# Sixteen gathers moved into the setup, and ScalarE fetching rows beside SyncE, in a two-layer graph network

**Profiler page.** One profiled execution on the slowest core, in us unless ns is written; L12 is line 12 of the kernel. 1 busy time (PEld: TensorE's weight loads), 2 busy tenths in 40 slices (PEclk: granted clock), 3 DMA queues, 4 the chain that ended last, 5 costly groups with the idle time before them and its releaser, 6 DMA issues. The chain is left out here.

```text
span 4230.4 us, 41991 instructions
## 1 busy us (share of the span) xinstructions
PE 2267.0 (54%) x6940; PEld 1196.1 (28%) x6940; DVE 2704.2 (64%) x4190; ACT 1722.0 (41%) x1956; POOL 3151.6 (74%) x3324
## 2 busy tenths in 40 slices
PE   4777777767777777676623333333333333333345
PEld 2434344434434444343611111111111111111123
DVE  6545544545554554454547778777787778877896
ACT  2222222222222222222225556655565556655572
POOL 5777777777777777777777777777777777777775
PEclk8656666666666566666556666665666656656666
DMA  5454454455445445444124444444444444444452
GB/s 180 153 171 161 148 174 163 149 164 173 148 159 178 148 156 181 149 155 148 55 82 157 153 169 170 160 153 157 169 164 160 146 169 169 160 157 152 162 179 85
DMA packets 194922, 654.37 MB, mean 155 GB/s; under 512 B 72994, under 2 KB 78169, under 8 KB 180188
## 3 DMA queue, kind: packets, MB, share of 16 engines
q10 hardware_dynamic: 69641, 476.37, 30.2%
q0 software_dynamic: 106080, 162.38, 15.6%
q1 hardware_dynamic: 18931, 12.95, 1.0%
HBM read 379.26 MB, written 272.16 MB: 154 GB/s over the span
## 5 line engine op out<-in xcount | busy, mean ns | idle before, releaser
L405 POOL DMA_INDIRECT h_src<-h_tab,sources x1582 | 1502.1, 950 | 507.1 <-issue 472.7
L956 POOL DMA_INDIRECT fetched<-tab,sources x1575 | 1488.6, 945 | 480.4 <-issue 480.1
L1256 PE MATMUL zb_ps<-fetched,ident 128*128 128x496 f32 (+7 forms) x440 | 407.9, 1018 | 1021.8 <-DMA fetched<-tab,sources 1021.8
L439 PE MATMUL hw<-w_twice,soft 128*128 128x128 f32 x1612 | 525.4, 425 | 548.2 <-DVE msg L630 544.2
L606 DVE TENSOR_SCALAR zc<-z,b1h 128x512 f32<-128x512 f32 x248 | 161.3, 650 | 862.5 <-PE z L424 860.8
L439 PEld LDWEIGHTS hw<-w_twice,soft 128*128 128x128 f32 x1612 | 381.5, 292 | 921.8 <-issue 894.0
L509 ACT ACTIVATE lg<-zc 128x512 f32<-128x512 f32 x248 | 136.3, 550 | 1203.7 <-DVE zc L606 1070.0
L1121 DVE TENSOR_TENSOR_SCAN units<-mask,zb_ps 128x512 f32<-128x512 f32 (+7 forms) x220 | 255.7, 1162 | 402.4 <-PE zb_ps L1256 386.5
L441 PE MATMUL hw<-w_twice,edge 128*128 128x128 f32 x1612 | 469.5, 390 | 0.0
L1249 PE MATMUL zb_ps<-units,ident 128*128 128x496 f32 (+7 forms) x440 | 314.1, 807 | 244.3 <-DVE pw_ps L1125 238.8
L998 ACT ACTIVATE wt<-wt 128x496 f32<-128x496 f32 (+7 forms) x220 | 131.2, 596 | 766.3 <-DVE wt L1124 761.5
(11 more groups left out here) (221 smaller groups left out, 3359.1 us busy)
## 6 DMA issues: line engine op xcount, KB each, us to landing
rbf<-in_rbf_t ACTq DMA_DIRECT2D x61, 1664.0 KB
s<-rows ACTq DMA_DIRECT2D x48, 1984.0 KB, 7.0
h_src<-h_tab SPq DMA_DIRECT2D x3840, 0.2 KB
fetched<-tab SPq DMA_DIRECT2D x3712, 0.5 KB
edge<-in_ef_t ACTq DMA_DIRECT2D x61, 832.0 KB, 7.6
s<-rows ACTq DMA_DIRECT2D x61, 832.0 KB, 4.6
v<-zeros ACTq DMA_DIRECT2D x61, 832.0 KB
vin<-v ACTq DMA_DIRECT2D x48, 992.0 KB
```

The source lines that it names most:

```text
L405: nc.gpsimd.indirect_dma_start(g[k % 2][:, t, :], None, d.h1_tab, bass.IndirectOffsetOnAxis(m.sources[:, edge_at:edge_at + 1], 0)).then_in ...
L439: nc.tensor.matmul(out[:, at:at + P], soft[k % 2][:, col:col + P], m.w2_twice[:, :], start=(r == 0), stop=False, skip_group_check=True)
L956: nc.gpsimd.indirect_dma_start(g[k % G2][:, t, :], None, d.tab2, bass.IndirectOffsetOnAxis(m.sources[:, edge_at:edge_at + 1], 0)).then_inc ...
L1256: nc.tensor.matmul(out[:, :, 1:], m.ident[:, :], g[k % G2][:, 0:SIZES2[k], c].rearrange("p t c -> p c t"), start=False, stop=True, skip_gr ...
```

**Timings so far.**

| what | value |
|---|---|
| median of three runs | 4236.2 us |
| profiled execution, its own time | 4232.41 us |
| its span in the trace | 4230.4 us |
| TensorE busy | 2267.0 us (54%) |
| VectorE busy | 2704.2 us (64%) |
| ScalarE busy | 1722.0 us (41%) |
| GpSimd busy | 3151.6 us (74%) |
| mean granted TensorE clock | 0.626 of full speed |

**Computes.**

```python
h = jnp.maximum(_layernorm(x, axis=-1), 0.0)
# first layer: rbf (edges x 128), edge_f (edges x 64)
h_e = softplus_b05(rbf @ W1 + b1) @ W2 + b2     # softplus with beta 0.5, threshold 14
m = h[src] * h_e + (edge_f @ W3 + b3)
x = x + jax.ops.segment_sum(m, dst, num_segments=N)
# second layer: attention over the edges of each destination, with relu and a segment softmax
h = jnp.maximum(_layernorm(x, axis=-1), 0.0)
x = x + attention_layer(h, src, dst)
```

**Modification.** Four things are edited together. The setup gathers the source rows of the first 16 tiles straight from x, and VectorE normalises them in place of gathering normalised rows after the barrier. The last tile is fetched by rows in three of four full chunks instead of one of two; of each such tile SyncE fetches 88 rows and ScalarE 40, ten after each of the chunk's four softplus steps. The first layer has three PSUM buffers instead of two; the mask of the scan has one instead of two, and is filled behind the scan of the chunk before. The semaphores follow.

```diff
+RAW = 16
-FETCHED1 = [k for k in range(CHUNKS) if k % 2 and SIZES[k] == K]
+ZSTEPS = -(-K // (2 * GROUP))
+FETCHED1 = [k for k in range(CHUNKS) if k % 4 and SIZES[k] == K]
+BY_SYNC = 88
+BY_SCALAR = (P - BY_SYNC) // ZSTEPS
...
# setup, GpSimd
+            pool.wait_ge(s.sources_in, 16)
+            for t in range(RAW):
+                nc.gpsimd.indirect_dma_start(m.early.raw[:, t, :], None, d.x,
+                                             bass.IndirectOffsetOnAxis(m.sources[:, t:t + 1], 0)).then_inc(s.raw_in, 16)
...
-        z = [pb(f"z{q}", [P, GC]) for q in range(2)]
+        z = [pb(f"z{q}", [P, GC]) for q in range(3)]
-        mask = [pb(f"mask1_{q}", [P, BANK]) for q in range(2)]
+        mask = pb("mask1", [P, BANK])
...
# message phase, SyncE
-                fetch_rows(nc, sp, m.row_at1, i, d.h1_tab, g[k % 2][:, SIZES[k] - 1, :], s.fetched1_in[k % 2])
+                fetch_rows(nc, sp, mybir.EngineType.SP, m.row_at1, i, 0, BY_SYNC, d.h1_tab, g[k % 2][:, SIZES[k] - 1, :], s.fetched1_in[k % 2])
# message phase, GpSimd
-                for t in range(SIZES[k] - (k in FETCHED1)):
+                for t in range(0 if k else RAW, SIZES[k] - (k in FETCHED1)):
# message phase, TensorE
-                if n >= 2:
-                    pe.wait_ge(s.sp_ready, n - 1)
+                if n >= 3:
+                    pe.wait_ge(s.sp_ready, n - 2)
# message phase, ScalarE
             def after_scan(k):
+                if k + 1 < CHUNKS:
+                    spread_mask(k + 1)
                 to_rows(k)
                 store(k)
...
             for n, (k, zi, _) in enumerate(STEPS):
                 softplus(n)
-                if zi == 0:
-                    spread_mask(k)
+                if k in FETCHED1:
+                    if k >= 2:
+                        act.wait_ge(s.msg_ready, GROUP_AT[k - 1])
+                    p0 = BY_SYNC + zi * BY_SCALAR
+                    fetch_rows(nc, act, mybir.EngineType.Activation, m.row_at1, FETCHED1.index(k), p0, p0 + BY_SCALAR, d.h1_tab,
+                               g[k % 2][:, SIZES[k] - 1, :], s.fetched1_in[k % 2])
...
# message phase, VectorE, at its start
+            dve.wait_ge(s.raw_in, 16 * RAW)
+            variance(nc, ch, s.raw_var, raw, raw, raw_sq, mean, var)
             prepare(nc, dve, s, m)
+            ch.then_wait(relu_of_norm(nc, ch, s.raw_std, 1, g[0][:, 0:RAW, :], raw, var))
```

More of the change, by code:

```diff
@@ L70 @@
 assert 2 <= LAG < ZGROUPS and K % 2 == 0 and GROUP == 4 and GROUP * P == BANK
+assert RAW % (2 * GROUP) == 0 and RAW < K
 assert STARTS2[-1] == T and max(SIZES2) == K2 and CB * (K2 + 1) == BANK and (CHUNKS2 - 1) % G2 == 0 and (G2 - 1) * K2 >= NB
@@ L87, with __init__ @@
 class Chain:
-    def __init__(self, eng, sem):
-        self.eng, self.sem, self.n = eng, sem, 0
+    def __init__(self, eng, sem, done=0):
+        self.eng, self.sem, self.n = eng, sem, done
     def step(self, ins):
@@ L124, in tiles_arrived, with fetch_rows @@
     by_row = [j for j in FETCHED1 if j <= k and j % 2 == k % 2 and STEPS[STEP_AT[j + 1] - 1][1] == z]
-    return sum(2 * c for j, y, c in STEPS if y == z and j <= k and j % 2 == k % 2) - len(by_row)
-def fetch_rows(nc, sp, at, row, table, tile, landed):
+    normalised = 2 * GROUP if k % 2 == 0 and z < RAW // (2 * GROUP) else 0
+    return sum(2 * c for j, y, c in STEPS if y == z and j <= k and j % 2 == k % 2) - len(by_row) - normalised
+def fetch_rows(nc, eng, engine, at, row, first, end, table, tile, landed):
     size = tile.shape[1] * 4
     by_byte = table.bitcast(mybir.dt.uint8).rearrange("n c -> (n c)").unsqueeze(0)
-    for p0 in range(0, P, ROWS_AT_ONCE):
+    for p0 in range(first, end, ROWS_AT_ONCE):
         _, starts = nc.values_load_multi_w_load_instructions(
-            at[row:row + 1, p0:p0 + ROWS_AT_ONCE], engines=[mybir.EngineType.SP], min_val=0, max_val=(NODES_PAD - 1) * size,
+            at[row:row + 1, p0:min(p0 + ROWS_AT_ONCE, end)], engines=[engine], min_val=0, max_val=(NODES_PAD - 1) * size,
             skip_runtime_bounds_check_because="an index of an edge is below the number of nodes")
         for p, start in enumerate(starts, p0):
-            sp.dma_start(tile[p:p + 1, :].bitcast(mybir.dt.uint8), by_byte[:, bass.ds(start, size)]).then_inc(landed, 16)
+            eng.dma_start(tile[p:p + 1, :].bitcast(mybir.dt.uint8), by_byte[:, bass.ds(start, size)]).then_inc(landed, 16)
 def over_channels(ap, n=C):
@@ L265, in _ @@
             finish(2)
+            m.setup_steps = ch.n
 def prepare(nc, dve, s, m):
@@ L317, in prepare, with search_table @@
     ch.then_wait(nc.vector.tensor_scalar(m.carried[:, :], m.carried[:, :], -1.0, None, ALU.add))
-def search_table(nc, dve, s, m):
-    ch = Chain(dve, s.table_dve)
+def search_table(nc, dve, s, m, done):
+    ch = Chain(dve, s.setup_dve, done)
     dve.wait_ge(s.table_in, 32)
@@ L377, in sum_phase @@
         run_of = lambda k: by_channel(run, k)
-        mask_of = lambda k: by_channel(mask[k % 2], k, C // 4)
+        mask_of = lambda k: by_channel(mask, k, C // 4)
         block = ctx.enter_context(nc.Block(no_gpsimd_drain=True))
@@ L398, in _ @@
         def _(pool):
-            pool.wait_ge(s.sources_in, 16)
             for k in range(CHUNKS):
-                for t in range(SIZES[k] - (k in FETCHED1)):
+                for t in range(0 if k else RAW, SIZES[k] - (k in FETCHED1)):
                     if k >= 2 and t % GROUP == 0:
@@ L419, in first_layer @@
                     pe.wait_ge(s.rbf_in[k % 2], 16 * (k // 2 + 1))
-                if n >= 2:
-                    pe.wait_ge(s.sp_ready, n - 1)
+                if n >= 3:
+                    pe.wait_ge(s.sp_ready, n - 2)
                 for h in range(2):
                     col = h * SIZES[k] // 2 * P + zi * GC
-                    last = nc.tensor.matmul(z[n % 2][h * C:(h + 1) * C, 0:count * P], m.w1h[:, :], rbf[k % 2][:, col:col + count * P],
+                    last = nc.tensor.matmul(z[n % 3][h * C:(h + 1) * C, 0:count * P], m.w1h[:, :], rbf[k % 2][:, col:col + count * P],
                                             start=True, stop=True)
@@ L513, in spread_mask @@
             def spread_mask(k):
[L514 to L517, removed]
+                if k:
+                    act.wait_ge(s.scan1_ready, 4 * k)
+                if k == 0 or SIZES[k] != SIZES[k - 1]:
+                    nc.scalar.copy(mask_of(k)[:, :, 0:1], zeros[:, 0:C // 4].unsqueeze(2))
                 nc.scalar.copy(mask_of(k)[:, :, 1:], over_channels(m.same[:, STARTS[k]:STARTS[k + 1]], C // 4)).then_inc(s.mask1_ready, 1)
@@ L537, in _ @@
                 load_edge(k)
+            act.wait_ge(s.raw_var, 1)
+            nc.scalar.activation(m.early.raw_stat[:, RAW:2 * RAW], m.early.raw_stat[:, RAW:2 * RAW], ACT.Sqrt).then_inc(s.raw_std, 1)
             nc.scalar.preload_act_table_set("natural_log_exp_and_others")
@@ L540, in _ @@
             act.wait_ge(s.prepared, 1)
+            act.wait_ge(s.row_at_ready, 2)
+            spread_mask(0)
             for n, (k, zi, _) in enumerate(STEPS):
                 softplus(n)
-                if zi == 0:
-                    spread_mask(k)
+                if k in FETCHED1:
[4 more added lines that the diff above has]
+                               g[k % 2][:, SIZES[k] - 1, :], s.fetched1_in[k % 2])
                 if n == STEP_AT[k + 1] - 1 and k + 2 < CHUNKS:
@@ L560, in _ @@
             ch.step(nc.vector.memset(open_t[:, :], 0.0))
+            raw, raw_sq, mean, var = m.early.raw[:, :, :], m.early.raw_sq[:, :, :], m.early.raw_stat[:, 0:RAW], m.early.raw_stat[:, RAW:2 * RAW]
+            dve.wait_ge(s.raw_in, 16 * RAW)
+            variance(nc, ch, s.raw_var, raw, raw, raw_sq, mean, var)
             prepare(nc, dve, s, m)
+            ch.then_wait(relu_of_norm(nc, ch, s.raw_std, 1, g[0][:, 0:RAW, :], raw, var))
             def below_nodes(w):
@@ L605, in clamp @@
                 cols = STEPS[n][2] * P
-                nc.vector.tensor_scalar(zc[n % 2][:, 0:cols], z[n % 2][:, 0:cols], m.b1h[:, 0:1], 14.0, ALU.add, ALU.min).then_inc(s.z_clamped, 1)
+                nc.vector.tensor_scalar(zc[n % 2][:, 0:cols], z[n % 3][:, 0:cols], m.b1h[:, 0:1], 14.0, ALU.add, ALU.min).then_inc(s.z_clamped, 1)
             def softplus_max(n):
@@ L614, in softplus_max @@
                 col, cols = zi * GC, count * P
-                nc.vector.scalar_tensor_tensor(soft[k % 2][:, col:col + cols], z[n % 2][:, 0:cols], m.b1h[:, 0:1], lg[n % 2][:, 0:cols],
+                nc.vector.scalar_tensor_tensor(soft[k % 2][:, col:col + cols], z[n % 3][:, 0:cols], m.b1h[:, 0:1], lg[n % 2][:, 0:cols],
                                                ALU.add, ALU.max).then_inc(s.sp_ready, 1)
@@ L620, in message @@
                 k, zi, _ = STEPS[n]
-                dve.wait_ge(s.gather1_in[k % 2][zi], 16 * tiles_arrived(n))
+                if tiles_arrived(n):
+                    dve.wait_ge(s.gather1_in[k % 2][zi], 16 * tiles_arrived(n))
                 if k in FETCHED1 and n + 1 == STEP_AT[k + 1]:
```

(15 more changed lines are left out.)

**Predicted.** GpSimd was taken to bound the message phase: 31 gathers less at 1.254 us save 38.9 us, minus 3 for the barrier and 6 for collisions, about 30 us less. Predicted 4,206 us, 8 times in 10 between 4,188 and 4,242.

**Effect.** Run time went up by 0.78%.

The changed kernel took 4270.34 us, median of six runs (4254.53 to 4284.29), beside 4237.59 us of the kernel before in the same comparison: a ratio of 1.0078, 95% interval 1.0059 to 1.0098. It is slower by 33 us where some 30 us less were forecast. The profiled execution has a span of 4272.9 us; the mean granted TensorE clock is 0.632 of full speed, 0.626 before.

The account below looks back on a forecast made before the run.

Parts of the forecast that it names:

- a later barrier: Setup: sixteen raw gathers need about 20 us and wait for the sources, so the barrier comes up to 3 us later.
- collisions: Message phase: some 6 us taken off the saving, for the engines that now carry rows having to keep up.
- The step that failed: ScalarE, message phase: ten rows per step cost about 4.5 us; with 4.38 us idle and 8 us steps, softplus stays ready.
- GpSimd's saving: Message phase: 31 gathers leave GpSimd's path at 1.254 us each, 38.9 us; about 30 us less after deductions.
- The setup: Raw tiles' normalisation on VectorE delays the first messages, but GpSimd needs none until its third chunk; barrier up to 3 us later.
- SyncE kept up: Message phase: three times 88 rows take SyncE 117 us per four chunks against GpSimd's 127 us, fitting with little spare.
- The rival: ScalarE's costlier row issues delay softplus; TensorE and VectorE's loop takes over, 0.8 us more per chunk, 4,265 us; slower: 0.20.

**Why the prediction was wrong.**

The prediction: 31 gathers less on GpSimd, 1.254 us each, give 38.9 us; 3 us go to a later barrier and 6 us to collisions; 4,206 us. Measured were 4270.34 us, 33 us more than before.

**The main cause is that ScalarE became the bound in the run of fetched chunks.** In a chunk whose last tile is fetched by rows, ScalarE was busy from one exponential to the next chunk's without any wait for another engine, 34.7 us, while GpSimd needs 25 x 1.254 = 31.4 us. Of the work in these 34.7 us, 11.3 us are four loads of addresses into registers and 14.3 us the issues of 40 rows. VectorE's wait for the logarithm rose from 9.2 to 107.3 us, GpSimd's wait for messages from 9.5 to 82.3 us, and a chunk took 32.38 us on average instead of 31.82. With the rows issued but the addresses loaded once, the kernel took 4196.0 us, and with all loads but two rows of ten 4194.4 us, both beside about 4,228 us of the kernel before. Either part by itself leaves ScalarE below GpSimd (34.7 less 11.3 or less some 11 us), and is hidden whole; together they stand over it. Moving the fourth step's rows into the other three did not help: 4287.2 us, slower still, with 9.8 us of loads a chunk left of 11.0.

Two rivals fall. With the raw tiles (the 16 gathered from x in the setup) kept and ScalarE's rows undone the kernel took 4213.7 us, and with the raw tiles undone and ScalarE's rows kept 4255.2 us, so the late start is not the cause. Nor are late loads of edge features behind the rows in ScalarE's queue: TensorE's longest wait for them was 3.5 us, 4.1 us before.

**The step that failed** was the price of ScalarE's rows, "ScalarE gets ten rows per step, about 4.5 us by the same rate", set against an idle 4.38 us and a step of 8 us. The four steps of the chunk measured 4.6, 6.3, 4.6 and 10.1 us, load and rows together: 25.6 us a chunk where 18 were forecast. SyncE's rate of 0.44 us a row carries a load of 32 addresses; ScalarE loads for ten, and came to 0.64 us a row. With the copy into rows (3.44 us), the mask, the softplus and the other DMA starts, some 10.6 us, a chunk at the forecast price would have been 28.6 us and still under GpSimd's 31.4; at the measured price it is over. The idle time that the step counted on was there on average, but at the wrong place: over four chunks ScalarE had about 113 us of work against GpSimd's 126.7, with some 13 us idle in the one chunk without fetched rows and none in the two before it.

**GpSimd's saving was right.** The two kernels above in which ScalarE is not full came out 32.2 and 33.6 us faster, and one without any row work on ScalarE 30.5 us, close to the 30 us forecast. The parts agree too: with the raw tiles alone, rows undone, 14.6 us, of 16 x 1.254 = 20.1 us of gathers; and 17.7 us more (4213.65 less 4195.98) for the 15 further tiles, which are 15 x 1.254 = 18.8 us of gathers.

**The setup was mis-described, and it did not matter.** The prediction had the barrier up to 3 us later. It did not move (VectorE passed it at 26.8 us, 26.7 before); the last raw gathers ran past it instead. VectorE's wait of 12.2 us for them and some 5.5 us of work on them put TensorE's start from 39.3 to 54.9 us, the first chunk 12 us late. Where ScalarE had room, that was made up by the 17th chunk (586.8 against 585.8 us), as the prediction assumed. Where it had none, it was not: 602.3 us.

**SyncE kept up**, as forecast: no wait for its rows shows in the changed kernel. **The rival** named in the prediction, row issues on ScalarE that cost more than SyncE's and delay softplus, was in the main the mechanism that came, though the loads made the cost and not the issues, 0.36 us each. That its 4,265 us lie near the measured 4,270 is partly luck: 0.8 us more in each of 61 chunks would be 49 us, 4,285 us on the kernel before, and measured were 0.56 us a chunk and a first chunk 12 us late. The third PSUM buffer and the single mask were not tried alone; every variant of the changed kernel that ran keeps them.

**What to carry to other kernels.**

Before work moves to an engine with idle time, add up that engine's whole period with the new work in it, DMA starts and register loads too, which a busy share leaves out, and compare it with the period of the engine that sets the pace: 34.7 against 31.4 us decided here. Do it for the chunks that get the work and not for the mean: over four chunks ScalarE's work was less than GpSimd's, and the kernel was slower all the same. A saving on the bounding engine is real only while the next engine stays under the new pace; and two additions that are each free can together cost more than the saving, so test them apart and together.

**What the runs showed of the hardware.**

A load of ten addresses into ScalarE's registers took between 1.15 and 6.6 us, while 32 on SyncE took between 2.03 and 8.23 us in the kernel before, with a median of 2.18. All 44 of ScalarE's loads above 5 us are those of the fourth step, which stand behind the chunk's store, edge load and zero fill. In the DMA view of the changed kernel from 1000 to 1020 us (busy share of the DMA engines in tenths, 40 slices of 0.5 us) the nines from 1003 to 1011 us cover the load that ran from 1004.5 to 1010.8 us:

```profile
DMA  1103019999968999799999414030036929999999
```

Whether the traffic or the queue of ScalarE holds the load up was not isolated. With the rows moved into three steps, the loads of 13 words in the second and third step, clear of that store, took a median of 3.0 us where those of ten had taken 2.4 and 1.2, so it is not the whole of it. The Trainium skill, page "Runtime: NRT & Kernel Launch", section "Instruction fetch mechanics", gives about 200 ns per register for the register loads from HBM that the runtime injects; by that ten would take 2 us, an estimate. The loads here read their addresses from SBUF, and their trace does not agree with that figure: 119 ns a register in the load of 1.193 us, 650 ns in that of 6.498 us, and the measurement decides.
